# Two weight pieces on ACT's queue, norms applied by GpSimd, two batches ranked at once, and new instruction lists

## The chip, the cores and the metric

The kernel runs on all 8 cores of one Trainium2 chip. Each core works on 8 of the 64 batches, with no exchange between cores. The time is device microseconds (us) of the slowest core. Engines are named PE (matmul; PEld is its weight load), DVE (vector), ACT (scalar), POOL (GpSimd) and SP (which only issues DMAs here).

## The reference

`x` is 64 batches of 64 tokens of width 128. Four blocks are added to it in turn, each fed a layer norm of the running `x`:

```python
x = x + L0_xattn(ctx_1024, norm(x), ...)     # 16 heads of 64, keys from [ctx; norm(x)], softmax over 128
x = x + L0_ffn(norm(x), ...)                 # 8 experts; each takes its best 16 tokens of a batch, silu MLP
x = x + L1_xattn(norm(x), ctx_1024, ...)     # 16 heads of 8, mask, softmax over 64, times a given probability
x = x + L1_ffn(norm(x), ...)                 # 16 experts, the best 2 per token, plus a shared one
```

In the second block `probs = softmax(x @ choice_w.T)` and `top_k(probs^T, 16)` picks tokens per expert and batch. The kernel turns this into a one-hot matrix: it ranks the tokens of each expert, numbers the chosen ones ("place"), and compares the numbers with slots.

## The kernel before

A core holds its 512 tokens as 4 tiles of 128 rows (2 batches each). The first block is a pipeline over 16 "slots" (`pc`, one batch and 8 heads each); the other three blocks run for two halves of 2 tiles, 0 and 1, which overlap: expert choice (`ec0`, `ec1`), masked scores and outputs (`as`, `ao`), gate-up and mixture (`mg`, `mx`). Each engine has one list in `ORDER`, written out by a planner: words such as `ec1:9` call step 9 of that stage for that engine, strictly in this order. An engine that waits for a semaphore holds up all that stands behind it in its list. A word `idle2:3` on PE stands for 3 matmuls on a tile of zeros, which keep PE busy where the planner saw a gap.

The start-up (`st`) decides when the first scores (`pc:0`, line 401) can begin. SP issues all loads in one queue, in `load_inputs`: half of `kv` (256 KB), then `wqk` in 4 pieces of 384 KB with the small `cols` (73 KB, the identity matrix among it) behind the first, then `wv`, the other half of `kv` and the rest. On PE the steps are the warm-up and 5 zero matmuls (`st:0`, `idle0:5`), the fold of piece 0 (`st:1`, line 370), the transposes of the normed `kv` (`st:3`, line 382), the folds of pieces 1, 2 and 3 (`st:2`, `st:9`, `st:10`), and between them four query matmul groups (`st:5` to `st:8`, line 335). DVE norms `kv` (lines 563 to 578), POOL takes the power.

`Norm` is used between blocks (`norm2` before `ec`, `norm3` before `as`, `norm4` before `mx`). DVE takes statistics and adds epsilon (lines 159 to 166), POOL takes the power (`rstd`, line 170), and DVE applies it (`z`, line 175), two instructions of 128x128. PE transposes `z` at lines 865, 1086 and 1451.

In `Choice`, step 9 of DVE ranks: the probabilities of a half are transposed to 16 rows (2 tiles by 8 experts) by 128 tokens (2 batches of 64), and `max`, which finds the 8 largest of a row, and `match_replace` run for each of the 2 batches, twice; then `taken`, a running sum `count` and their product `place` go over all 128 columns.

## Time and profile before

| | |
|---|---|
| median of 3 runs | 161.61 us (161.51 to 164.69) |
| the profiled execution, as timed | 163.17 us |
| its span on the slowest core (core 5), first to last instruction | 160.6 us |
| spans of all 8 cores | 158.1 to 160.6 us |
| granted TensorE clock, all cores | 1.000 |

The span leaves out some 2.6 us around the first and last instruction. All times below count from the start of a core's own span.

### The profile page before, as it was taken

To read this page: it belongs to the slowest core of one execution; us is meant where nothing else is said; L and a number is where in the kernel's file an instruction comes from. 1 tells how busy PE (TensorE), PEld (TensorE's weight loads), DVE (VectorE), ACT (ScalarE), POOL (GpSimd) and SP (SyncE) were. 2 spreads that over 40 slices of the span, in tenths; PEclk is the share of its full clock that TensorE was granted. 3 is DMA by queue.
4 is the path that set the end of the run, shared out by engine and by line. 5 is a ranking of instruction groups with operands and counts; after the bars stand their busy time and mean duration, and the time that the engine had idled before them with its cause. 6 is when DMAs were issued, how large, how long until landed. Compare 5 with 4: busy or idle time off the path is not lost.

```text
span 160.6 us, 4660 instructions; the slowest of 8 cores (158.1 to 160.6 us)
## 1 busy us (share of the span) xinstructions
PE 147.5 (92%) x1446; PEld 117.5 (73%) x1446; DVE 103.8 (65%) x318; ACT 87.4 (54%) x317; POOL 49.7 (31%) x73
## 2 busy tenths in 40 slices
PE   5869899999999999999999789999896899999993
PEld 1238799999979898868997434774463578998992
DVE  1266899775826547787125884189769887857582
ACT  3015546769449683865492126993581973167320
POOL 1020313555225227555601770305428041100000
PEclk9999999999999999999999999999999999999999
DMA  3999995000000000000005970000000000000001
GB/s 68 167 291 377 278 321 210 4 4 0 4 0 0 6 2 6 0 0 4 0 4 191 221 163 5 4 0 0 4 2 0 0 4 2 2 0 4 0 0 65
DMA packets 3814, 9.69 MB, mean 60 GB/s; under 512 B 720, under 2 KB 1360, under 8 KB 3536
## 3 DMA queue, kind: packets, MB, share of 16 engines
q1 hardware_dynamic: 3792, 9.41, 20.8%
q8 instruction: 12, 0.20, 0.5%
q14 instruction: 10, 0.08, 0.2%
HBM read 9.15 MB, written 0.26 MB: 59 GB/s over the span
## 4 chain that ended last, share of the span: by engine, by line
PE 66%; DVE 10%; ACT 8%; issue 7%; DMA 4%; POOL 1%; DVEq 1%; ACTq 0%; POOLq 0%
PE bank L401 9%; PE bank L1372 8%; PE bank L335 6%; PE bank L346 6%; ACT at_exp L1134 5%; PE bank L1441 5%; PE bank L429 5%; PE bank L444 5%; PE bank L415 4%; DMA kv<-in_kv 4%; PE bank L1220 2%; PE bank L809 2%; DVE norm_z L175 2%; PE bank L1491 1%; PE bank L1234 1%
## 5 line engine op out<-in xcount | busy, mean ns | idle before, releaser
L646 POOL TENSOR_TENSOR pc_probs<-pc_exp,pc_exp_rsum 128x512 f32<-128x512 f32 x16 | 16.6, 1040 | 29.0 <-PE bank L415 17.9
L487 ACT ACTIVATE pc_exp<-bank,pc_neg_max 128x128 f32<-128x128 f32 x64 | 22.7, 376 | 5.3 <-DVE pc_neg_max L602 4.1
L401 PE MATMUL bank<-pc_kvT,pc_q 128*128 128x128 f32 x128 | 17.1, 278 | 0.5 <-DVE pc_q L522 0.5
L401 PEld LDWEIGHTS bank<-pc_kvT,pc_q 128*128 128x128 f32 x128 | 15.7, 191 | 1.0 <-issue 0.7
L522 DVE COPY pc_v<-bank 128x512 f32<-128x512 f32 x16 | 11.0, 685 | 6.9 <-PE bank L346 6.9
L498 ACT ACTIVATE pc_probsT<-bank 128x512 f32<-128x512 f32 x16 | 9.6, 603 | 10.3 <-PE bank L415 10.3
L1134 ACT ACTIVATE at_exp<-bank,at_neg_max 128x64 f32<-128x64 f32 x48 | 13.2, 332 | 3.3 <-DVE at_neg_max L1146 3.3
L487 ACT ACTIVATION_READ_ACCUMULATOR pc_exp<-bank,pc_neg_max 128x1 f32 x64 | 13.8, 216 | 0.0
L1382 ACT ACTIVATE mg_silu<-bank 128x256 f32<-128x256 f32 x18 | 6.8, 385 | 11.7 <-PE bank L1372 6.6
L602 DVE TENSOR_REDUCE pc_neg_max<-bank 128x4 f32<-128x512 f32 x16 | 11.0, 688 | 3.2 <-PE bank L401 3.1
L170 POOL TENSOR_TENSOR norm_rstd<-norm_vareps,minus_half 128x2 f32<-128x2 f32 x6 | 4.2, 705 | 23.7 <-DVE norm_vareps L166 23.7
L809 PE MATMUL bank<-zero 128*128 128x512 bf16 x39 | 11.4, 401 | 0.0
L429 PEld LDWEIGHTS bank<-pc_probsT,pc_v 128*64 128x64 f32 x256 | 8.1, 138 | 2.3 <-issue 1.9
L415 PE MATMUL bank<-cols,pc_probs 128*128 128x128 f32 x64 | 9.7, 276 | 0.0
L335 PE MATMUL bank<-pc_kvT_hi,pc_A_hi 128*128 128x256 f32 x32 | 9.6, 300 | 0.0
L429 PE MATMUL bank<-pc_probsT,pc_v 128*64 128x64 f32 x256 | 9.2, 225 | 0.4 <-ACT pc_probsT L498 0.4
L1441 PE MATMUL bank<-wd,mx_hid 128*128 128x128 f32 x64 | 9.4, 276 | 0.1
L522 DVE COPY pc_q<-bank 128x512 f32<-128x512 f32 x12 | 8.1, 681 | 2.1 <-PE bank L335 2.1
L335 PE MATMUL bank<-pc_kvT_lo,pc_A_hi 128*128 128x256 f32 x32 | 9.0, 282 | 0.0
L335 PE MATMUL bank<-pc_kvT_hi,pc_A_lo 128*128 128x256 f32 x32 | 9.0, 282 | 0.0
L1102 PE MATMUL bank<-kv_keys_by_pair,at_queries 128*128 128x512 f32 x16 | 8.7, 624 | 0.3 <-ACT at_queries L1116 0.2
L1556 DVE TENSOR_TENSOR mx_hid<-bank,mg_prod 128x256 f32<-128x256 f32 x16 | 6.6, 420 | 3.1 <-PE bank L1491 2.8
(188 smaller groups left out, 383.8 us busy)
## 6 DMA issues: line engine op xcount, KB each, us to landing
w<-in_w SPq DMA_DIRECT2D x2, 1024.0 KB, 13.5
wqk<-in_wqk SPq DMA_DIRECT2D x4, 384.0 KB, 9.3
wg<-in_wg SPq DMA_DIRECT2D x1, 576.0 KB, 5.0
wu<-in_wu SPq DMA_DIRECT2D x1, 576.0 KB, 9.0
wd<-in_wd SPq DMA_DIRECT2D x1, 576.0 KB, 10.9
kv<-in_kv SPq DMA_DIRECT2D x2, 256.0 KB, 8.3
wv<-in_wv SPq DMA_DIRECT2D x1, 512.0 KB, 11.1
wout<-in_wout SPq DMA_DIRECT2D x1, 512.0 KB, 10.4
```

What stands on the lines that cost most here:

```text
L335: mm = pe.matmul(bank[:, e * 256:(e + 1) * 256], w[:, h, :], x[:, lat[0], lat[1]], start=(n == 0), stop=(n == 2))
L401: mm = pe.matmul(bank[c % 2][:, k * P:(k + 1) * P], self.q[:, b, h:h + 2, :], self.kvT[:, b, :], start=True, stop=True)
L415: mm = pe.transpose(self.t_bank(t)[:, k * P:(k + 1) * P], self.pn[t % 2][:, k, :], G["ident"])
L429: mm = pe.matmul(bank[4][e * DH0:(e + 1) * DH0, at:at + S], self.v[i % 4][:, (2 * k + e) * DH0:(2 * k + e + 1) * DH0], self.pT[i % 4][:, k ...
L487: e = act.activation(self.ex[i][:, k, :], bank[i][:, k * P:(k + 1) * P], ACT.Exp, bias=self.nmax[i][:, k:k + 1], scale=-1.0, accum_out=sel ...
L522: dve.tensor_copy(dst, src).then_inc(self.s_vc if kind == "v" else self.s_q_dve, 1)
L602: dve.tensor_reduce(self.nmax[c % 2][:], bank[c % 2][:].rearrange("p (k j) -> p k j", k=4), AX, ALU.min).then_inc(self.s_mx, 1)
L646: pool.tensor_tensor(self.pn[n % 2][:], self.ex[n % 2][:], self.rz[n % 2][:].unsqueeze(2).to_broadcast((P, 4, P)), ALU.mult).then_inc(self ...
L809: pe.matmul(self.bank[:], zero[:, 0:P], zero[:], start=True, stop=True)
L1134: e = act.activation(self.ex[i][:, j, :], bank[i][:, j * S:(j + 1) * S], ACT.Exp, bias=self.nmax[i][:, j:j + 1], scale=-1.0, accum_out=Non ...
L1372: mm = pe.matmul(bank[:, i * HT * P:(i + 1) * HT * P], w[name][:, cols], z[:], start=(n == 0), stop=(n == 2))
L1441: mm = pe.matmul(self.total[:, t * D:(t + 1) * D], hid[:, t * P:(t + 1) * P], self.G["wd"][:, m, :], start=(m == 0 and t == 0), stop=(m == ...
```

## The change

Pieces 1 and 3 of `wqk` are issued by ACT, as its first two instructions, and no longer by SP. `apply` of every norm runs on POOL as two `tensor_scalar`, right behind POOL's own power, or a few steps later. For the ranks the probabilities of a half are laid out by two matmuls as 48 rows by 64 tokens (batch 0 in rows 0 to 15, batch 1 in rows 32 to 47), so that one `max` and one `match_replace` serve both batches; `place` adds 16 for the second batch from a constant column `skip`, and goes back through two matmuls. `taken`, `count` and `place` become a step of their own, the statistics of `norm3` and `norm4` too, and the mixture's ranks are cut differently into steps. All five lists are new.

```diff
-        self.ones = self.sb("ones", [HT * E0, P])
+        self.ones = self.sb("ones", [48, S])
+        self.skip = self.sb("slots_of_first_batch", [48, 1])
         self.zero = self.sb("zero", [P, 512], BF16)
         self.scratch = self.sb("tables", [P, 8])
-        self.in_resid, self.s_ones = self.sem("in_resid"), self.sem("s_ones")
+        self.in_resid, self.s_ones, self.s_skip = self.sem("in_resid"), self.sem("s_ones"), self.sem("s_skip")
...
-    def apply(self, dve):
-        dve.wait_ge(*self.s_rs.at(1))
+    def apply(self, pool):
+        pool.wait_ge(*self.s_rs.at(1))
         for k in range(HT):
-            dve.scalar_tensor_tensor(self.z[:, k, :], self.x(k), self.mv[:, k, 0:1],
-                                     self.rstd[:, k:k + 1].to_broadcast((P, D)), ALU.subtract, ALU.mult
-                                     ).then_inc(self.s_z.sem, 1)
+            pool.tensor_scalar(self.z[:, k, :], self.x(k), self.mv[:, k, 0:1], self.rstd[:, k:k + 1], ALU.subtract,
+                               ALU.mult).then_inc(self.s_z.sem, 1)
...
     def scalar_start(self, act, k):
         G = self.G
         if k == 0:
+            for r in (1, 3):
+                G.load(act, "wqk", r, slice(2 * r, 2 * r + 2))
...
+        if k == 23:
+            dve.memset(G.skip[0:32, :], 0.0).then_inc(G.s_skip, 1)
+            dve.memset(G.skip[32:48, :], float(K0)).then_inc(G.s_skip, 1)
...
-            pe.transpose(self.small[0:self.R, self.PT:self.PT + P], self.probs[:].rearrange("p t e -> p (t e)"), ident
-                         ).then_inc(self.s_pt.sem, 1)
+            for b in range(2):
+                rows = slice(b * S, (b + 1) * S)
+                mm = pe.matmul(self.small[32 * b:32 * b + self.R, self.PT:self.PT + S],
+                               self.probs[rows].rearrange("p t e -> p (t e)"), ident[rows, rows], start=True, stop=True)
+            mm.then_inc(self.s_pt.sem, 1)
         if k == 10:
-            pe.wait_ge(*self.s_v.at(11))
-            pe.transpose(self.small[:, self.PL:self.PL + self.R], self.place[:], ident[0:self.R, 0:self.R]).then_inc(self.s_pl.sem, 1)
+            pe.wait_ge(*self.s_v.at(7))
+            for b in range(2):
+                rows = slice(32 * b, 32 * b + self.R)
+                mm = pe.matmul(self.small[b * S:(b + 1) * S, self.PL:self.PL + self.R], self.place[rows],
+                               ident[rows, rows], start=True, stop=True)
+            mm.then_inc(self.s_pl.sem, 1)
...
-        if k == 1:
-            self.norm2.apply(dve)
...
-            src = self.small[0:R, self.PT:self.PT + P].rearrange("p (b s) -> p b s", b=2)
+            src = self.small[0:48, self.PT:self.PT + S]
             for r in range(K0 // 8):
-                for b in range(2):
-                    dve.max(self.best[r][:, b, :], src[:, b, :]).then_inc(self.s_v.sem, 1)
-                dve.wait_ge(*self.s_v.at(4 * r + 2))
-                for b in range(2):
-                    dve.match_replace(self.left[r][:, b, :], self.best[r][:, b, :], src[:, b, :], -1.0
-                                      ).then_inc(self.s_v.sem, 1)
-                dve.wait_ge(*self.s_v.at(4 * r + 4))
-                src = self.left[r]
-            dve.tensor_scalar(self.taken[:], self.left[1][:].rearrange("p b s -> p (b s)"), -1.0, None, ALU.is_equal
-                              ).then_inc(self.s_v.sem, 1)
+                dve.max(self.best[r][:], src).then_inc(self.s_v.sem, 1)
+                dve.wait_ge(*self.s_v.at(2 * r + 1))
+                dve.match_replace(self.left[r][:], self.best[r][:], src, -1.0).then_inc(self.s_v.sem, 1)
+                dve.wait_ge(*self.s_v.at(2 * r + 2))
+                src = self.left[r][:]
+        if k == 23:
+            dve.tensor_scalar(self.taken[:], self.left[1][:], -1.0, None, ALU.is_equal).then_inc(self.s_v.sem, 1)
             dve.wait_ge(G.s_ones, 1)
-            dve.wait_ge(*self.s_v.at(9))
+            dve.wait_ge(G.s_skip, 2)
+            dve.wait_ge(*self.s_v.at(5))
 
             dve.tensor_tensor_scan(self.count[:], G.ones[:], self.taken[:], 0.0, ALU.mult, ALU.add).then_inc(self.s_v.sem, 1)
-            dve.wait_ge(*self.s_v.at(10))
-            dve.tensor_tensor(self.place[:], self.count[:], self.taken[:], ALU.mult).then_inc(self.s_v.sem, 1)
+            dve.wait_ge(*self.s_v.at(6))
+            dve.scalar_tensor_tensor(self.place[:], self.count[:], G.skip[:, 0:1], self.taken[:], ALU.add, ALU.mult
+                                     ).then_inc(self.s_v.sem, 1)
...
+        if k == 24:
             for t in range(HT):
                 self.norm3.stats(dve, t, self.s_x.at(1))
             for t in range(HT):
                 self.norm3.mean_var(dve, t)
-        if k == 22:
-            self.norm3.apply(dve)
 
     def gpsimd(self, pool, k):
         if k == 0:
             self.norm2.power(pool)
+        if k == 1:
+            self.norm2.apply(pool)
         if k == 12:
             pool.wait_ge(*self.s_oh.at(HT))
             pool.tensor_tensor(self.ohg[:], self.oh[:], self.probs[:].unsqueeze(3).to_broadcast((P, HT, E0, SLOTS)),
                                ALU.mult).then_inc(self.s_ohg.sem, 1)
         if k == 21:
             self.norm3.power(pool)
+        if k == 22:
+            self.norm3.apply(pool)
...
+        if k == self.LAST + 2:
...
-        if k == self.LAST + 1:
-            self.norm4.apply(dve)
 
     def gpsimd(self, pool, k):
         if k == self.LAST:
             self.norm4.power(pool)
+        if k == self.LAST + 1:
+            self.norm4.apply(pool)
...
+        if k == 7:
             dve.wait_ge(*self.s_sm.at(5))
...
     "tensor": (
-        "st:0 idle0:5 st:1 idle2:2 st:3 st:2 idle5:3 st:9 st:5:8 st:10 pc:0 pc:7 pc:1 pc:5 pc:12 st:4 pc:8 "
...
-        "pc:129 ec0:14:15 pc:137 ec0:16:18 idle0:4 ec0:20 ec1:2 kv:1 ec1:4 kv:2 idle2:2 as0:0 ec1:8 as0:2 idle7:5 "
-        "as0:4 idle7:1 ec1:10 idle7:3 ec1:12 as0:9 idle6:1 as0:14 ec1:14:16 ao0:0 ec1:17:18 ao0:4 ec1:20 ao0:2 "
-        "as0:19 idle5:1 ao0:6 ao0:8 as1:0 idle7:2 as1:2 ao0:12 ao0:10 as1:4 ao0:14 as1:9 ao0:16 idle0:4 ao1:0 "
-        "as1:14 as1:19 mx0:0 ao1:4 ao1:2 mx0:2 idle0:5 mg0:0 ao1:8 ao1:6 mg0:3 ao1:12 mx0:9 ao1:10 mg0:6 "
...
+        "st:0 idle0:5 st:1 st:3 idle2:3 st:2 idle5:2 st:5:6 st:9 st:7:8 st:10 idle4:1 pc:0 pc:7 pc:1 pc:5 pc:12 "
+        "pc:8 st:4 pc:19:20 pc:14:16 pc:26 pc:33 pc:21 pc:34 pc:40 pc:23 pc:28 pc:30 pc:35 pc:31 pc:47 pc:37 "
...
+        "pc:121 pc:109 ec0:14 pc:129 ec0:15:16 pc:137 ec0:17:18 idle0:4 ec0:20 ec1:2 kv:1 ec1:4 kv:2 idle2:3 "
+        "as0:0 ec1:8 idle2:1 as0:2 idle7:5 as0:4 ec1:10 as0:9 ec1:12 idle6:6 ao0:0 ec1:14:18 as0:14 ec1:20 ao0:2 "
+        "ao0:4 as0:19 idle5:2 ao0:6 idle5:1 as1:0 ao0:8 as1:2 ao0:12 ao0:10 as1:4 ao0:14 as1:9 ao0:16 idle0:4 "
+        "ao1:0 as1:14 as1:19 mx0:0 ao1:4 ao1:2 mx0:2 idle0:4 ao1:6 mg0:0 ao1:8 mg0:3 idle6:1 ao1:12 ao1:10 mx0:9 "
...
     "scalar": (
-        "st:0:2 st:5 st:3:4 st:7 st:13 st:9 st:14 st:10 st:8 st:15:16 st:6 pc:0 pc:5 st:11:12 pc:19 pc:7 pc:16 "
...
+        "st:0:2 st:5 st:3:4 st:7 st:13:14 st:8:10 st:15:16 st:6 pc:0 pc:5 pc:7 st:11:12 pc:19 pc:14 pc:16 pc:21 "
...
     "vector": (
...
-        "ec0:0:1 pc:71 pc:91 pc:78 ec0:5 pc:98 pc:85 ec0:7 pc:105 pc:92 ec0:9 pc:99 pc:112 ec0:11 pc:106 ec0:13 "
-        "pc:109 pc:137 ec0:17 ec1:0:1 ec0:21 kv:1 ec1:5 ec0:22 ec1:7 kv:2 ec1:9 as0:5 ec1:11 as0:10 as0:8 ec1:13 "
...
+        "pc:81 ec0:0 pc:64 pc:84 pc:71 pc:91 pc:78 pc:98 ec0:5 ec0:7 pc:85 pc:105 pc:92 ec0:9 pc:112 ec0:23 pc:99 "
+        "ec0:11 pc:106 ec0:13 pc:109 pc:137 ec1:0 ec0:17 ec0:21 ec0:24 kv:1 ec1:5 ec1:7 kv:2 ec1:9 ec1:23 as0:5 "
+        "ec1:11 as0:10 as0:8 ec1:13 ao0:1 ec1:17 as0:13 as0:15 ec1:21 ec1:24 ao0:3 ao0:5 as0:20:21 as0:18 ao0:9 "
...
     "gpsimd": (
-        "st:0:1 st:5 st:2 pc:7 mx1:0 pc:14 pc:21 st:6 pc:28 pc:35 pc:42 pc:49 pc:56 pc:63 kv:2:3 pc:70 pc:77 "
-        "ec0:0 pc:84 kv:0 pc:91 pc:98 pc:105 kv:1 pc:112 kv:4 ec0:12 kv:5:7 mx0:0 ec1:0 ec0:21 kv:8 mw:0 kv:9 "
-        "as0:0 mw:1 as0:8 ec1:12 as0:13 ec1:21 mw:2 as0:18 as0:23 as1:0 mw:3 ao0:16 as1:8 mw:4 mw:6 as1:13 as1:18 "
-        "mw:5 mw:7 as1:23 ao1:16 "
+        "st:0:1 st:5 st:2 pc:7 pc:14 pc:21 pc:28 pc:35 mx0:0 st:6 pc:42 pc:49 kv:0 pc:56 pc:63 kv:1 pc:70 kv:2 "
+        "pc:77 kv:3:4 ec0:0:1 pc:84 pc:91 kv:5 pc:98 kv:6 pc:105 pc:112 ec0:12 kv:7 ec1:0 kv:8 ec1:1 ec0:21:22 "
+        "as0:0 mx1:0 kv:9 ec1:12 mw:0 mw:6 as0:8 mw:7 mw:1:2 as0:13 ec1:21:22 mw:3 as0:18 mw:4 as0:23 ao0:16 "
+        "as1:8 ao0:17 as1:13 as1:18 mw:5 as1:0 as1:23 ao1:16:17 "
...
     for r in range(FOLDS):
-        G.load(sp, "wqk", r, slice(2 * r, 2 * r + 2))
+        if r % 2 == 0:
+            G.load(sp, "wqk", r, slice(2 * r, 2 * r + 2))
```

## Rows read from the trace of the kernel before

**Rows 1.** The page, part 1: busy time, share and instructions of each engine.

```profile
PE 147.5 (92%) x1446; PEld 117.5 (73%) x1446; DVE 103.8 (65%) x318; ACT 87.4 (54%) x317; POOL 49.7 (31%) x73
```

**Rows 2.** Whom PE waited for from 58 to 130 us: total, times, longest.

```profile
PE bank L1451 <- DVE norm_z L175: 1.3, 1, 1.3
PE bank L1086 <- DVE norm_z L175: 0.7, 1, 0.7
...
PE bank L875 <- DVE ec_probs L981: 0.6, 1, 0.6
...
PE bank L879 <- DVE ec_place L1002: 0.4, 1, 0.4
```

**Rows 3.** Line 809 from 18 to 158 us: duration in ns, min/median/max.

```profile
L809 PE MATMUL bank<-zero x29: 376/379/390, 85.4 to 156.4; 128*128 128x512 bf16 x29
```

**Rows 4.** Chain of waits of cores 5, 4 and 2: start, us, what.

```profile
core 5 of [0, 1, 2, 3, 4, 5, 6, 7], span 160.6 us
...
1.07 5.98 DMA kv<-in_kv
...
17.99 2.02 PE bank L401 x16
...
core 4 of [0, 1, 2, 3, 4, 5, 6, 7], span 158.9 us
...
2.45 7.56 DMA wqk<-in_wqk
...
16.47 2.02 PE bank L401 x16
...
core 2 of [0, 1, 2, 3, 4, 5, 6, 7], span 158.1 us
...
15.60 2.02 PE bank L401 x16
```

**Rows 5.** Core 4 by stretches: each engine's busy us, clock, DMA share, GB/s.

```profile
2.00:8.00 6.00, 5.90 (x18) 2.08 (x18) 2.26 (x12) 0.74 (x2) 1.01 (x1) 1.00 0.90 180
8.00:9.00 1.00, 1.00 (x12) 0.69 (x10) 0.39 (x2) 0.48 (x2) 0.00 (x0) 1.00 0.99 252
9.00:10.00 1.00, 0.40 (x4) 0.16 (x2) 0.99 (x3) 0.18 (x1) 0.00 (x0) 1.00 1.03 283
```

**Rows 6.** Timeline of core 4, PE's first fold and the transposes.

```profile
7.71 0.71 PE L370 MATMUL bank<-wqk 64*128 64x128 f32 x8
...
8.80 0.60 PE L382 MATMUL bank<-cols,kv 128*128 128x128 f32 x4
```

**Rows 7.** Timeline of core 5, PE's transposes and the first query matmul.

```profile
10.66 1.07 PE L382 MATMUL bank<-cols,kv 128*128 128x128 f32 x4 [1.02 <-DVE kv L578]
...
13.71 0.38 PE L335 MATMUL bank<-pc_kvT_hi,pc_A_hi 128*128 128x256 f32 x1
```

**Rows 8.** Lines 175 and 783: duration of one in ns, min/median/max.

```profile
L175 DVE SCALAR_TENSOR_TENSOR norm_z<-resid,norm_meanvar,norm_rstd x12: 331/350/1133, 62.1 to 139.7; 128x128 f32<-128x128 f32 x12
...
L783 POOL TENSOR_SCALAR kv_wo<-aw,cols x2: 380/380/381, 63.9 to 64.2; 128x128 f32<-128x128 f32 x2
```

**Rows 9.** Timeline of core 5, second half's ranks, first half's `norm4`.

```profile
93.24 0.35 DVE L988 MAX8 ec_best<-bank 16x8 f32<-16x64 f32 x2
...
96.13 0.28 DVE L1002 TENSOR_TENSOR ec_place<-ec_count,ec_taken 16x128 f32<-16x128 f32 x1
...
120.97 0.71 POOL L170 TENSOR_TENSOR norm_rstd<-norm_vareps,minus_half 128x2 f32<-128x2 f32 x1 [3.67 <-DVE norm_vareps L166]
...
122.41 1.38 DVE L175 SCALAR_TENSOR_TENSOR norm_z<-resid,norm_meanvar,norm_rstd 128x128 f32<-128x128 f32 x2
```

**Rows 10.** Timeline of core 5, ACT's table loads and one step behind them.

```profile
104.06 1.28 ACT L1134 ACT_TABLE_LOAD   x1
...
106.38 0.60 ACT L952 ACTIVATE ec_y<-bank 128x512 f32<-128x512 f32 x1
...
128.73 1.28 ACT L1382 ACT_TABLE_LOAD   x1
```

## What is expected of the change

> **What bounds the kernel now.** I read the page first. PE is busy 92% of the span [rows 1], so the question is which idle time of PE the change can take away. I then read the chain of waits of each core, from its first instruction to the first scores at line 401. On the eight cores the scores begin between 15.60 us (core 2) and 17.99 (core 5); span less that start is 142.5 on core 2, 142.4 on core 4 and 142.6 on core 5, and between 142.4 and 142.7 on all [rows 4]. The whole difference between cores is therefore made by loads in the first 18 us, and the rest is one fixed schedule of about 142.6 us. On core 5 the chain begins with a late `kv` (5.98 us to land); on core 4, and on most others, with piece 1 of `wqk`, which landed at 10.01 [rows 4].
>
> The profiled execution took 163.17 us, that is 160.6 of span and 2.6 around it. With 2.6 around it, the median of 161.61 is 159.0 of span, which means first scores at 16.4 on the slowest core, as on core 4 here. So the profile shows a late core that the median run doesn't have, and I work from a start at 16.4 plus 142.6 plus 2.6.
>
> Third, I read PE's waits. After the start they are few and name their causes: 1.3 us and 0.7 for `z` of a norm, 0.6 for the probabilities that are ranked, 0.4 for `place` [rows 2]. Beside them PE runs 29 matmuls on zeros [rows 3], idle time in another form; a later end of a chain that these cover costs nothing.
>
> **The norms.** DVE's `z` takes 331 to 1133 ns a tile, 350 in the median, and POOL's like operation at line 783 took 380 [rows 8]. So two tiles on POOL are 0.76 us against 0.70: no gain in work. The gain is in the queue. `rstd` of `norm4` was done at 121.68, but `z` began at 122.41 behind other work of DVE and took 1.38 for two tiles [rows 9]. In the new list POOL has one short copy (step 8 of `as1`) between power and apply, so I expect `z` at about 122.8 in place of 123.8: 1.0 us of PE's wait of 1.3. For `norm3` of the first half the wait of 0.7 should go, but the new list puts one zero matmul more ahead of it, so 0.5. What it costs: POOL is held 0.76 longer six times. For `norm2` of the first half this stands ahead of `pc:84`, a softmax step that PE's transposes wait for; I put 0 to 0.7 on it and take 0.1, because PE transposed something else at that place. POOL's new list also moves its preparation of keys and the fill of the values forward between softmax steps; POOL is busy 31% of the span [rows 1], and I put 0 to 0.5 on that and take 0.
>
> **The ranks.** From the first `max` to the end of `place` the second half takes 93.24 to 96.41, 3.17 us [rows 9]. Half of the `max` and `match_replace` instructions go, and the three operations behind them run over 64 columns and not 128; I estimate 1.0 us less, bounds 0.5 to 1.5. The two matmuls in place of one transpose, at two places in each half, and the two fills of the new column (on DVE during the first block) I cost at 0.1 in sum. The new wait of DVE for the column ends during the first block, long before `place`; only `count` and `place` stand behind it. PE's waits of 0.6 and 0.4 depend on this chain, and so does DVE's next work, the row minimum of the first scores.
>
> **The lists.** They decide what is kept. The lists have 31 zero matmuls after the start against 29, at most 0.4 each [rows 3], so nothing is saved there, and up to 0.8 is lost if they no longer cover a gap. In the stretch from 91 to 107 us the second scores now go ahead of the gather of `ec1`, and DVE's second row minimum comes sooner. But PE's next block waits for ACT: the output step at line 952 came at 106.38, behind exponentials and a table load of 1.28 [rows 10], all of which stay. Following the queues there, I expect that step 0.7 to 0.8 us earlier. Around `norm4` the 1.0 us is cut again by ACT: the gate-up stage's first activation stands behind another table load, at 128.73 [rows 10], that can move only as far as the last exponential of the second half, some 0.6. So I take 0.8 + 0.6 = 1.4 us for all after the start. The bounds are 0 (each gain is turned into another wait) and 3.0 (all four waits [rows 2]).
>
> **The two pieces on ACT's queue.** Removed from SP: two issues of some 0.4, so that all behind them, from `wv` on, is issued 0.8 sooner. They hid behind data that was late anyway: on core 4 the DMA engines were 88% busy or more from 2 us on (0.90, 0.99, 1.03 [rows 5]). What moves is the order of bytes. ACT issues pieces 1 and 3 at about the time at which SP issues `kv` and piece 0. ACT's table load and first exponential stand behind these two issues and have until 8 us, so that costs nothing there. But the fold of piece 0 is still PE's first step, the transposes stand behind it, and both need SP's queue. On core 4 the fold began at 7.71 and the transposes took 0.60 from 8.80 [rows 6]. The bounds:
> - Below: nothing of SP's is delayed. Fold at 7.71, 0.71 long, transposes at once (the two zero matmuls between are gone), done at 9.02.
> - Above: both queues get equal turns up to `cols`, so 713 KB of SP's take as long as 1,426 KB. Core 4 had moved 1,080 KB by 8 us, 1,332 by 9, and 283 a us after that [rows 5], so 9.3. Landing lags: piece 1 and all ahead of it are 1,097 KB, moved at 8.1, and it landed at 10.0, 1.9 later. That gives 11.3 for the fold and 12.6 for the end of the transposes.
> - Taken: `kv` is issued first and keeps a lead, and piece 0 finishes beside piece 1. Then 1,024 KB precede it, nearly as many as preceded piece 1's landing at 10.0; but piece 1 takes its turns partly after it, so I go two thirds of the way from 7.7 to 10.0. Fold at 9.3, transposes done at 10.6.
>
> From the end of the transposes to the first query matmul core 5 took 1.98 us (11.73 to 13.71), and from there to the scores 4.28 (17.99) [rows 4, 7]. Both stay, but in the new list a fold (0.71) goes between the second and third query group; 0.4 of it shows, as before the last query copy was held back by DVE's remainders of the same fold. So 6.66 in sum: scores at 15.7, 17.3 or 19.3, against 16.4. The start costs 0.8 (from a gain of 0.7 to a loss of 2.8).
>
> **The sum.** 161.61 - 1.4 + 0.8 = 161.0 us, no change that a measurement of this kernel can tell (about 2%, 3.2 us).
>
> **The rivals.** First, the queue helps: SP's pieces are hardly delayed, because the engines' slow start (180 GB/s on average up to 8 us, against 283 at 9 to 10 [rows 5]) leaves room for a second queue. Then piece 1, the head of the chain on most cores, is off the path: a gain of 0.7 with 1.4 to 3.0 behind it, 159.5 to 157.9. For it speaks that piece 1 ends the wait on most cores; against it, that the engines are already busy.
>
> Second, and slower: equal turns. `kv` waits for piece 1, and piece 0 and `cols` for piece 3, which nobody needs until 14 us. It gives 161.6 + 2.8 - 1.4 = 163.0, and 164.4 with nothing gained behind; a core as late as core 5, by 1.5 us, would pass 165. From a fold of piece 0 after about 9.9 on, the loss at the start is larger than the 1.4 behind it. The Trainium skill, page "DMA: Bandwidth & Descriptors", section "Queues, rings and completion order", says that each DMA engine takes turns between the queues it has work for; and the section "Issuing engines are not separate DMA queues" says that issuing from several engines saves only sequencer time. By that rule this rival is what happens at the start; no row here shows two queues at work.
>
> Third, it doesn't do what it says after the start: `z` on POOL is no sooner and the lists give the ranks' time back as zero matmuls. Then 161.6 + 0.8 = 162.4.
>
> **How the numbers follow.** Forecast 0.42, the queue helps 0.30, equal turns 0.20, nothing after the start 0.08. The range goes from 158.0 (nearly the end of the first rival) to 164.0 (most of the second) and leaves out about 0.2. About half of the first rival lies under 158.4, so faster by over 2%: 0.16; somewhat under half of the second, with a late core, over 164.8: 0.09; within 2%: 0.75.
>
> **What would show it.** Line 370's first fold on each core: at 9.3 by the forecast, 7.7 by the first rival, past 10.5 by the second. The first scores at 17.3, and span less that start at 141.2. PE's wait for `z` at line 1451 under 0.4, at 1086 none; place ready some 2.2 us after the first `max`. Wrong would be a start that moves by over 2 us either way, or a rest still at 142.6.

## The result and the profile after

The changed kernel takes 168.66 us in the median (168.51 to 168.84) against 161.93 for the kernel before in the same series: a ratio of 1.040, with a 95% interval from 1.033 to 1.047. It is slower by 6.7 us. 161.0 had been forecast, and the range ended at 164.0. Some executions of a kernel run in a slower state; medians and ranges here are of all executions, ratios of those without it.

Span less first scores, the measure taken from [rows 4], splits the loss. On the eight cores the scores begin between 19.0 and 22.5 us (median 20.8; before 15.6 to 18.0, median 16.6), and the rest is 144.3 to 144.6 us (before 142.4 to 142.7). So 4.2 us are lost in the start and 1.8 behind it. The slowest core, 5, is the one whose scores begin last.

The page of the changed kernel on core 5: busy time by engine (compare [rows 1]), TensorE's granted clock in 40 slices, and the two DMA queues with what they moved.

```profile
PE 150.3 (90%) x1461; PEld 119.5 (72%) x1461; DVE 99.5 (60%) x296; ACT 87.3 (52%) x317; POOL 58.9 (35%) x85
...
PEclk9985899999999999999999999999999999999999
...
q1 hardware_dynamic: 3504, 8.63, 17.6%
q10 hardware_dynamic: 288, 0.79, 2.3%
```

POOL has 9 us more and DVE 4 less, which is mostly the norms' move. q10 is ACT's queue with its two pieces. The clock row has a dip in the third to fifth slice that the kernel before doesn't have.

PE's first fold on core 5 in the kernel before:

```profile
8.39 0.72 PE L370 MATMUL bank<-wqk 64*128 64x128 f32 x8 [0.81 <-DMA wqk<-in_wqk]
```

The timeline of PE on the same core in the changed kernel, the steps of [rows 6, 7], and from its chain the first `kv` and the scores, as in [rows 4].

```profile
11.01 0.81 PE L370 MATMUL bank<-wqk 64*128 64x128 f32 x8 [4.58 <-DMA wqk<-in_wqk]
12.37 1.22 PE L382 MATMUL bank<-cols,kv 128*128 128x128 f32 x4 [0.55 <-DVE kv L583]
...
16.43 0.78 PE L335 MATMUL bank<-pc_kvT_hi,pc_A_hi 128*128 128x256 f32 x1
```

```profile
1.06 7.67 DMA kv<-in_kv
...
22.50 2.02 PE bank L401 x16
```

The same core by stretches; the column behind POOL's is the granted clock, as in [rows 5].

```profile
8.00:10.00 2.00, 0.00 (x0) 0.00 (x0) 1.07 (x7) 0.00 (x0) 0.00 (x0) 1.00 0.95 315
10.00:12.00 2.00, 0.81 (x8) 0.55 (x8) 0.60 (x5) 0.09 (x1) 1.04 (x1) 0.88 1.05 326
12.00:14.00 2.00, 1.63 (x6) 1.06 (x7) 1.63 (x6) 0.57 (x2) 0.00 (x0) 0.50 1.02 380
14.00:16.00 2.00, 2.00 (x12) 0.99 (x10) 0.99 (x3) 0.42 (x1) 0.00 (x0) 0.50 1.03 313
16.00:18.00 2.00, 2.00 (x10) 1.64 (x9) 1.21 (x3) 0.66 (x2) 0.00 (x0) 0.50 0.93 281
18.00:20.00 2.00, 2.00 (x19) 1.74 (x18) 0.69 (x1) 0.78 (x2) 0.00 (x0) 0.92 0.98 285
```

Two things are to be seen. The fold waits 4.58 us for piece 0. And behind that wait PE works at a clock of 0.50 (the lower level, 1.2 GHz) until some 18 us: from the end of the transposes (13.59) to the first query matmul it takes 2.84 us and from there to the scores 6.07, where [rows 4, 7] had 1.98 and 4.28. In 8.00:10.00 the clock is still at 1.00 while PE stands idle; from 12 us on, with PE at work again, it is at 0.50.

Where the bytes went: issues on core 5 of the changed kernel, KB each and median us to landing.

```profile
wqk<-in_wqk ACTq DMA_DIRECT2D x2, 384.0 KB, 8.8
wqk<-in_wqk SPq DMA_DIRECT2D x2, 384.0 KB, 9.9
...
cols<-in_cols SPq DMA_DIRECT2D x1, 73.5 KB, 9.5
```

ACT's pieces, which nobody needs first, land as soon as SP's, which TensorE needs first. Over the eight cores piece 0 landed between 8.5 and 11.1 us: 1.9 to 4.5 after piece 1, and 0.3 to 1.1 before piece 3.

Behind the start, PE's waits from 58 to 160 us on core 5, in place of those of [rows 2].

```profile
PE bank L1464 <- POOL norm_z L176: 1.3, 2, 0.7
PE bank L1477 <- DVE mx_weight_parts L1561: 1.1, 1, 1.1
PE bank L870 <- POOL norm_z L176: 0.9, 2, 0.7
PE bank L1098 <- POOL norm_z L176: 0.9, 2, 0.6
```

The waits for the probabilities and for `place` are gone; the one for `z` of `norm4` (now line 1464) is as long as before, but in two parts, one for each tile; two waits for other `z` and a wait for the mixture's weights have come. The price of `z` on POOL, beside [rows 8]:

```profile
L176 POOL TENSOR_SCALAR norm_z<-resid,norm_meanvar,norm_rstd x12: 783/792/797, 66.0 to 145.9; 128x128 f32<-128x128 f32 x12
```

And DVE, then POOL, at the wait for the weights, same core.

```profile
134.81 1.02 DVE L1557 TENSOR_TENSOR mx_weight<-mx_left,mx_probs 128x32 f32<-128x32 f32 x1
135.94 0.57 DVE L1559 CAST mx_weight_parts<-mx_weight 128x32 fp32r<-128x32 f32 x1
136.62 0.19 DVE L1561 TENSOR_TENSOR mx_weight_parts<-mx_weight,mx_weight_parts 128x32 f32<-128x32 f32 x1
```

```profile
134.79 1.00 POOL L1338 TENSOR_TENSOR mw_wu_low<-wu,mw_wu_high 128x384 fp32r<-128x384 f32 x1 [0.15 <-POOL mw_wu_high L1336]
135.75 0.72 POOL L1185 TENSOR_TENSOR resid<-resid,rows 128x256 f32<-128x256 f32 x1
```

A product of 32 columns took 1.02 us, from the start to the end of POOL's subtraction; the third line, of the same size, took 0.19. The cast ended, too, with POOL's next operation.

### The profile page after: what moved, and what is told of

It is laid out like the page before. It is cut to its first block, busy times and chain, and to the rows that moved or that the text cites. A ratio compares the mean times of both kernels' runs of the same rounds, so it can differ in the third digit from the quotient of the medians.

```text
span 166.8 us, 4682 instructions; the slowest of 8 cores (163.6 to 166.8 us)
## 1 busy us (share of the span) xinstructions
PE 150.3 (90%) x1461; PEld 119.5 (72%) x1461; DVE 99.5 (60%) x296; ACT 87.3 (52%) x317; POOL 58.9 (35%) x85
## 4 chain that ended last, share of the span: by engine, by line
PE 66%; DVE 11%; issue 9%; POOL 6%; DMA 5%; DVEq 1%; ACT 1%; POOLq 1%; ACTq 0%
PE bank L401 8%; PE bank L335 8%; PE bank L346 6%; PE bank L1385 5%; DMA kv<-in_kv 5%; PE bank L444 4%; PE bank L429 4%; PE bank L1454 3%; PE bank L415 3%; PE bank L1114 3%; PE bank L814 3%; POOL norm_z L176 3%; PE bank L910 2%; PE bank L930 2%; POOL norm_rstd L171 2%
## 5 line engine op out<-in xcount | busy, mean ns | idle before, releaser
L401 PEld LDWEIGHTS bank<-pc_kvT,pc_q 128*128 128x128 f32 x128 | 15.8, 191 | 1.1 <-issue 0.5
L1395 ACT ACTIVATE mg_silu<-bank 128x256 f32<-128x256 f32 x18 | 6.6, 383 | 12.6 <-PE bank L1385 6.3
L489 ACT ACTIVATION_READ_ACCUMULATOR pc_exp<-bank,pc_neg_max 128x1 f32 x64 | 13.1, 205 | 0.0
L814 PE MATMUL bank<-zero 128*128 128x512 bf16 x42 | 12.5, 410 | 0.0
L335 PE MATMUL bank<-pc_kvT_hi,pc_A_hi 128*128 128x256 f32 x32 | 10.3, 322 | 0.0
L176 POOL TENSOR_SCALAR norm_z<-resid,norm_meanvar,norm_rstd 128x128 f32<-128x128 f32 x12 | 9.4, 792 | 0.7 <-POOL norm_rstd L171 0.7
```

The source lines that it names most:

```text
L176: pool.tensor_scalar(self.z[:, k, :], self.x(k), self.mv[:, k, 0:1], self.rstd[:, k:k + 1], ALU.subtract, ALU.mult).then_inc(self.s_z.sem, 1)
L335: mm = pe.matmul(bank[:, e * 256:(e + 1) * 256], w[:, h, :], x[:, lat[0], lat[1]], start=(n == 0), stop=(n == 2))
L401: mm = pe.matmul(bank[c % 2][:, k * P:(k + 1) * P], self.q[:, b, h:h + 2, :], self.kvT[:, b, :], start=True, stop=True)
L489: e = act.activation(self.ex[i][:, k, :], bank[i][:, k * P:(k + 1) * P], ACT.Exp, bias=self.nmax[i][:, k:k + 1], scale=-1.0, accum_out=sel ...
L814: pe.matmul(self.bank[:], zero[:, 0:P], zero[:], start=True, stop=True)
```

## The experiments

Each run is given with its ratio to the kernel before in its own series, the first scores (median of the eight cores) and the rest (span less first scores). On most cores of one run the rest agrees within 0.1 to 0.4 us, so it tells apart what the whole time can't; a few cores of runs 2, 4, 7, 10 and 11 have 0.4 to 1.2 more. The expectations of the first four runs call it theory A that ACT's queue lengthens the start and `z` on POOL the rest.

**1. All four pieces on SP's queue, all else as changed.**

```
-            for r in (1, 3):
-                G.load(act, "wqk", r, slice(2 * r, 2 * r + 2))
...
-        if r % 2 == 0:
-            G.load(sp, "wqk", r, slice(2 * r, 2 * r + 2))
+        G.load(sp, "wqk", r, slice(2 * r, 2 * r + 2))
```

> The changed kernel with all four wqk pieces on SP's queue again, lists and all else as changed. Theory A (two separate losses: the two queues share the engines and let PE go cold, some 4.2 us at the start; z on POOL, 0.79 a tile, some 1.8 us after it): first scores back at 16 to 17, median 164 to 165, span less that start still 144.3. Theory B (the new lists lose the time, at the start by the later folds and behind it by the new order): first scores at 19 or later, median 167 to 169.

Measured: 164.80 us, ratio 1.012 (1.005 to 1.020). Scores at 15.8, rest 144.3 to 144.6. The whole loss of the start is gone, the rest is what it was. On core 5 of this run:

```profile
wqk<-in_wqk SPq DMA_DIRECT2D x4, 384.0 KB, 6.5
...
kv<-in_kv SPq DMA_DIRECT2D x2, 256.0 KB, 6.2
cols<-in_cols SPq DMA_DIRECT2D x1, 73.5 KB, 4.3
```

`cols` lands in 4.3 us in place of 9.5.

**2. `z` back on DVE, ACT's queue kept.** In the lists, the steps for `z` stand in DVE's list near the places that they had before.

```
-            pool.tensor_scalar(self.z[:, k, :], self.x(k), self.mv[:, k, 0:1], self.rstd[:, k:k + 1], ALU.subtract,
-                               ALU.mult).then_inc(self.s_z.sem, 1)
+            dve.scalar_tensor_tensor(self.z[:, k, :], self.x(k), self.mv[:, k, 0:1],
+                                     self.rstd[:, k:k + 1].to_broadcast((P, D)), ALU.subtract, ALU.mult
+                                     ).then_inc(self.s_z.sem, 1)
```

> The changed kernel with z applied by DVE again, as one step of DVE's new list each, where it had a place before; ACT's queue kept. Theory A: first scores still at 19 to 22, span less that start 141 to 142.6, median 165 to 167. Theory B: span less that start stays at 144, median 168 to 169.

Measured: 169.09 us, ratio 1.039 (1.031 to 1.046). Scores at 21.0; rest 144.0 to 144.2 on five cores and 145.1 to 145.3 on three, on which the granted clock fell to 0.53 to 0.62 for some 4 us between 114 and 122 us. Missed: with `z` taken off POOL the rest is hardly shorter. Run 4 shows what stands in its place.

**3. ACT's queue alone, in the kernel before.** The edit is the reverse of that of run 1.

> The kernel before with one edit, pieces 1 and 3 on ACT's queue. Theory A: piece 0's fold at 9 to 11 and not 7.7, a granted clock of 0.5 for some us behind it, first scores at 19 to 21, median 165 to 167, span less that start 142.6. Theory B: within 1 us of the kernel before.

Measured: 166.85 us, ratio 1.027 (1.022 to 1.032). Scores between 17.3 and 21.2, median 19.2; rest 142.4 to 142.6, as before. So the queue by itself makes the start late and touches nothing else. In the time, which hangs on the slowest core, it costs 4.5 us (162.31 for the kernel before in this series). On the median core it costs 2.6 and not 4.2, although the transposes end as late as in the changed kernel (12.3 and 12.4 us in the median). On three cores (0, 2 and 4) the granted clock stayed at 1.00, and the scores came 8.2 to 8.8 us after the first fold; on the five where it fell to 0.50 they came 9.3 to 10.7 after it. In the changed kernel it fell on all eight. The other 1.6 us of the median core came only with the new start list beside the queue; that list alone costs nothing (run 8). Why the clock fell on more cores with it isn't shown.

**4. Both undone: pieces on SP, `z` on DVE; ranks and lists are left.**

> The changed kernel with both undone: only the ranks of two batches at once and the new lists are left. Theory A: both losses gone, first scores at 16 to 17, span less that start 141 to 142.6, median 160 to 162. Theory B: most of the loss is still there, median 165 to 168.

Measured: 165.78 us, ratio 1.018 (1.011 to 1.026). Scores at 16.2, rest 144.0 to 145.0. Missed again. Two of PE's waits, and two rows of DVE, on core 6 of this run; run 2 has the same waits:

```profile
PE bank L1242 <- DVE ao_probsT L1276: 1.8, 1, 1.8
PE bank L1476 <- DVE mx_weight_parts L1560: 1.1, 1, 1.1
```

```profile
109.13 0.76 DVE L176 SCALAR_TENSOR_TENSOR norm_z<-resid,norm_meanvar,norm_rstd 128x128 f32<-128x128 f32 x2 [0.74 <-POOL norm_rstd L171]
109.81 0.68 DVE L1276 TENSOR_TENSOR ao_probsT<-bank,gpT 128x512 f32<-128x512 f32 x1
```

The wait of 1.8 us comes with the edit itself: at the place that `z` of `norm3` got in DVE's list, DVE waits 0.74 for POOL's power and works 0.76 ahead of the product `ao_probsT`, which PE needs. Run 1 has no wait for this product at that place. So these two runs put a new loss where the old one was, and don't price `z` on POOL. The wait of 1.1 us for the weights, for which `z` on POOL isn't to blame, is in both and in run 1; it led to the rows of DVE and POOL shown above.

**5. Run 1 with POOL clear of the weights.** One edit in POOL's list, which moves the split of the up weights (`mw:5`) and the addition to the residual (`as1:0`) ahead:

```
-        "as1:8 ao0:17 as1:13 as1:18 mw:5 as1:0 as1:23 ao1:16:17 "
+        "as1:8 ao0:17 as1:13 mw:5 as1:0 as1:18 as1:23 ao1:16:17 "
```

> The changed kernel with all four pieces on SP's queue, and in GpSimd's list the split of the up weights (step mw:5) and the addition to the residual (as1:0) moved ahead of as1:18, into time in which GpSimd idles; no other engine's order is changed. Theory C (a clash): span less first scores is 144.4 and not 142.5 because VectorE's product mx_weight, two operands in SBUF, waits for GpSimd's subtraction (1.03 us in place of 0.19), and the cast behind it for the addition (0.57 in place of 0.13). With GpSimd idle there both are short, TensorE's wait of 1.1 us for mx_weight_parts goes, and the rest is 143.3 to 143.5; about 163.7 us. Theory O (the order): the new lists put the weights late, whatever GpSimd does; the product stays near 1 us, the rest at 144.4 and the time at 164.8.

Measured: 163.43 us, ratio 1.001 (0.997 to 1.005). Rest 143.1 to 143.4: 1.1 us less. Theory C holds. DVE's order is the same as in run 1, and the product is short (core 6):

```profile
128.51 0.19 DVE L1555 TENSOR_TENSOR mx_weight<-mx_left,mx_probs 128x32 f32<-128x32 f32 x1
128.80 0.18 DVE L1557 CAST mx_weight_parts<-mx_weight 128x32 fp32r<-128x32 f32 x1
```

The Trainium skill, page "SBUF — State Buffer", section "Who interferes with whom", says that a VectorE instruction with two inputs in SBUF and a GpSimd instruction that reads SBUF contend, and that the second to issue blocks until the first is finished. The trace agrees: 1.02 us beside POOL, 0.19 without it.

**6. `z` on POOL alone, in the kernel before**, each step right behind POOL's power. The edits in DVE's and in POOL's list for the first half's `norm2` (the others are alike):

```
-        "ec0:0:1 pc:71 pc:91 "
+        "ec0:0 pc:71 pc:91 "
...
-        "ec0:0 pc:84 kv:0 "
+        "ec0:0:1 pc:84 kv:0 "
```

> The kernel before with z of the norms on GpSimd right behind its power, and nothing else of the change. By the prediction's step z of norm4 is ready 1.0 us sooner and of norm3 0.5 sooner: rest 141.5 to 142.0. Theory C: z takes 0.79 us a tile on GpSimd and so 1.58 for two, it begins some 0.7 sooner than on VectorE and ends 0.5 sooner; what GpSimd did at that time (the split of the gate weights) comes later and may meet VectorE's next operations with two operands in SBUF: rest 142.0 to 142.7. A rival: the norms on GpSimd are what lengthens the rest by themselves, 143.5 or more.

Measured: 165.49 us, ratio 1.020 (1.013 to 1.027). Rest 146.3 to 146.5, 3.8 more than before; missed by all but the last rival. PE's waits on core 5:

```profile
PE bank L1450 <- POOL norm_z L175: 1.5, 2, 0.9
PE bank L1085 <- POOL norm_z L175: 1.4, 2, 1.0
PE bank L864 <- POOL norm_z L175: 1.2, 2, 0.6
PE bank L878 <- DVE ec_place L999: 1.0, 1, 1.0
PE bank L414 <- POOL pc_probs L645: 0.8, 1, 0.8
```

The waits for `z` are 4.1 in sum; in [rows 2] two of them are 2.0. `pc_probs` is what stood behind `z` in POOL's queue. This step, which the prediction counted as a gain of 1.5, is a loss of 3.8 in the lists of before; with the ranks and the new lists (run 1) the rest is 2.0 shorter than here.

**7. The ranks alone, in the kernel before.** The diff's edits of the ranks, and in DVE's list the steps that they need (`ec0:9 ec0:23` for `ec0:9`).

> The kernel before with the ranks of two batches at once (its memsets, its four small matmuls in place of two transposes) and nothing else of the change, steps in the order of the lists before. Both theories: the chain from the first max to place is 1 us shorter, TensorE's waits of 0.6 and 0.4 shrink, the four matmuls cost 0.4 more than the two transposes: rest 141.8 to 142.5, about 161.5 us. A rival (the ranks' new matmuls hold TensorE up): rest 143 or more.

Measured: 163.32 us, ratio 1.009 (1.006 to 1.011). Rest 142.9 to 143.0 on six cores, 0.4 more than before, and 144.1 to 144.2 on two. Half a miss: the chain is shorter, but the time isn't. PE's wait for `place` is gone and its wait for `z` of `norm3` has grown from 0.7 to 1.1 us, so that the waits' sum is the same; and the new matmuls cost PE time. In this run the next matmul begins 0.22 us after the first of the four records, at each of the four places; after the transposes of the kernel before it began 0.12 to 0.16 us later (core 5). That is 0.34 in sum.

**8. The new lists of the start block alone, in the kernel before.**

```
-        "st:0 idle0:5 st:1 idle2:2 st:3 st:2 idle5:3 st:9 st:5:8 st:10 pc:0 "
+        "st:0 idle0:5 st:1 st:3 idle2:3 st:2 idle5:2 st:5:6 st:9 st:7:8 st:10 idle4:1 pc:0 "
```

> The kernel before with the changed kernel's lists for the start block alone (TensorE, ScalarE and VectorE up to the first step of the next block), all pieces on SP's queue. If the order of the start is what brought the first scores from 16.5 to 15.7 us in the run with one queue, they come at 15.7 here too and the rest stays at 142.5: 161.0 us or a little less, 0.7 us under the kernel before. A rival: the pieces landed sooner in that run by chance, scores at 16.5 and no change.

Measured: 162.85 us, ratio 1.005 (1.001 to 1.008). Scores at 16.0 (15.7 to 17.0), rest 142.6. No gain in the time. Runs with the old start list had medians of 15.6 to 16.1 (runs 6, 7 and 9), so the earlier scores of run 1 don't come from its list: the rival holds.

**9. The kernel before with POOL clear of `z`.**

```
-        "as1:0 mw:3 ao0:16 as1:8 mw:4 mw:6 as1:13 as1:18 "
+        "as1:0 mw:3 mw:4 mw:6 ao0:16 as1:8 as1:13 as1:18 "
```

> The kernel before with one edit in GpSimd's list: the split of the gate weights and the cast behind it (steps mw:4 and mw:6) go ahead of the power of the first half's norm4, into 3.6 us in which GpSimd idles; in the kernel before they run while VectorE works on z. Theory C (VectorE's operations with two operands in SBUF and GpSimd's hold each other up): z's two tiles take 0.7 us in place of 1.39, TensorE's wait of 1.3 for z falls to 0.6, and the rest from 142.5 to 141.8 to 142.0; about 161.4 us in a series in which the kernel before takes 162.0. A rival (the second tile of z was late for another reason, a wait for the first one, say): z stays at 1.39 and the rest at 142.5.

Measured: 161.38 us, ratio 0.995 (0.993 to 0.998). Rest 141.8 to 141.9. On core 6 the two tiles took 0.65 us, and the wait fell to 0.5:

```profile
120.11 0.65 DVE L175 SCALAR_TENSOR_TENSOR norm_z<-resid,norm_meanvar,norm_rstd 128x128 f32<-128x128 f32 x2
```

```profile
PE bank L1451 <- DVE norm_z L175: 0.5, 1, 0.5
```

So the 1.38 us of [rows 9] and the 1133 ns of [rows 8] were this same clash, to be seen in the trace of before: on core 5 the long tile ran from 122.66 to 123.79, beside POOL's split of the gate weights from 122.66 to 123.65.

**10. Two columns in GpSimd's scalings, in the kernel before.**

```
-                pool.tensor_scalar(self.wo[:, jj, :], G["aw"][:, 3, :], G.col(f"jj{jj}"), 1.0, ALU.mult, ALU.mult
+                pool.tensor_scalar(self.wo[:, jj, :], G["aw"][:, 3, :], G.col(f"jj{jj}"), G.col(f"jj{jj}"), ALU.mult, ALU.mult
```

> The kernel before; GpSimd's two scalings by a column (of wo, 128x128, and of the keys by pair, 128x512) multiply by the column twice, two column operands in place of a column and a constant; the columns hold zeros and ones, so that the result is the same. If the second column operand is what makes z take 0.79 us a tile on GpSimd where the prediction took 0.38 from the scaling of wo, that scaling goes from 0.38 to some 0.79. If not (z's operand or place is the cause), it stays at 0.38.

Measured in one execution, on core 4: 460 ns in place of 380.

```profile
L783 POOL TENSOR_SCALAR kv_wo<-aw,cols x2: 459/460/462, 62.8 to 63.2; 128x128 f32<-128x128 f32 x2
```

The second column is 0.08 of the 0.41 us that had to be explained.

**11. The changed kernel with TensorE kept at work in the start.**

```
-        "st:0 idle0:5 st:1 st:3 idle2:3 "
+        "st:0 idle0:20 st:1 st:3 idle2:3 "
```

> The changed kernel with 20 matmuls on zeros in place of 5 ahead of the first fold, so that TensorE works while it waits for the pieces. Theory: of the 4.2 us by which the first scores are later, 1.5 to 2.5 are work at a granted clock of 0.50 behind the wait; here the clock stays at 1.00, the first scores come at 19.0 to 20.3 (the late pieces alone) on cores that had 20.4 to 22.5, and the time is 166.5 to 167.5. A rival: the loss is the pieces' arrival alone and the clock costs nothing, or the added matmuls end later than the pieces land: scores at 20.5 to 22.5 as in the changed kernel.

Measured: 166.04 us, ratio 1.024 (1.020 to 1.029). Scores at 18.1 to 20.1, median 19.3; rest 144.2 to 144.6 on seven cores. The granted clock on core 5 is 1.00 in every stretch:

```profile
10.00:12.00 2.00, 2.00 (x18) 1.15 (x17) 1.72 (x6) 0.75 (x3) 0.00 (x0) 1.00 0.95 333
```

So, by the medians of one execution each, some 1.5 of the 4.2 us of the start are the clock, and some 2.7 the late pieces.

**12. The changed kernel, ACT's loads behind the landing of `kv`.**

```
+            G.wait(act, "kv", 0)
             for r in (1, 3):
```

> The changed kernel, in which ScalarE waits for the first piece of kv to land ahead of its two loads. Theory (the two queues share the engines, and what TensorE needs first comes later): kv lands at 4 to 4.5 us again and not at 5 to 8.8, the fold of piece 0 begins at 8 to 9, the scores come at 17 to 18.5; the rest stays at 144.4: 164.5 to 166. A rival (a second queue costs as such, whenever it starts): no better than the changed kernel, scores at 19 to 22.5.

Measured: 170.26 us, ratio 1.049 (1.044 to 1.054). A miss, and an instructive one. `kv` landed at 4.1 to 4.5 on seven cores, and the folds of piece 0 began at 6.4 to 8.7, as forecast or sooner; but the scores came at 21.2 to 24.5; the rest stays at 144.3 to 144.6. On core 3 PE now waits for piece 1:

```profile
6.36 0.71 PE L370 MATMUL bank<-wqk 64*128 64x128 f32 x8
...
15.66 1.22 PE L370 MATMUL bank<-wqk 64*128 64x128 f32 x8 [5.88 <-DMA wqk<-in_wqk]
```

```profile
wqk<-in_wqk SPq DMA_DIRECT2D x2, 384.0 KB, 4.8
wqk<-in_wqk ACTq DMA_DIRECT2D x2, 384.0 KB, 12.0
```

The queue that started second needed 12.0 us for pieces of the size that SP's queue had in 4.8. The rival (a second queue costs whenever it starts) fits the time; the rows give the reason: the last piece that TensorE needs sets the start, and beside a queue that SP had filled for 3.4 us, the pieces issued at 4.50 came late. Equal turns of the two queues don't give this: while ACT's first piece (384 KB) took from 4.50 to 15.52, three of SP's loads of 1,152 KB together landed between 7.88 and 12.32 (piece 2, `wv`, the second half of `kv`). What set these shares isn't shown.

**13. Four forms of `z` on GpSimd**, at lines 178, 180, 182 and 184; the first three leave out a part of the norm.

```
+            if "2" in self.tag:
+                pool.tensor_scalar(z, x, mean, rstd, ALU.mult, ALU.mult).then_inc(done, 1)
+            elif "3" in self.tag:
+                pool.tensor_scalar(z, x, mean, 1.0, ALU.subtract, ALU.mult).then_inc(done, 1)
+            elif self.half == 0:
+                pool.tensor_scalar(z, x, rstd, 1.0, ALU.mult, ALU.mult).then_inc(done, 1)
+            else:
+                pool.tensor_scalar(z, x, mean, rstd, ALU.subtract, ALU.mult).then_inc(done, 1)
```

> The changed kernel with all pieces on SP's queue, in which GpSimd's z leaves out parts of the norm so that its forms can be priced side by side: in norm2 x times the mean times rstd (two columns, no subtraction), in norm3 x minus the mean times a constant (one column), in norm4 of the first half x times rstd times a constant (one column, no subtraction), in the second half as it was. A tile of z took 0.79 us where the scaling of wo by a column took 0.38, and by two 0.46. If the subtraction is dear, norm3 stays near 0.79 and norm2 falls to 0.46, norm4's first half to 0.38. If each column that sits in a tile of its own costs a fetch, norm2 stays near 0.79 and the two forms with one column fall to 0.4 to 0.6. If it is the source or the place (the residual, other work beside it), all stay near 0.79.

Measured in one execution, groups of core 5 (busy us, mean ns):

```profile
L180 POOL TENSOR_SCALAR norm_z<-resid,norm_meanvar 128x128 f32<-128x128 f32 x4 | 2.8, 717 | 0.3 <-POOL norm_rstd L171 0.3
...
L178 POOL TENSOR_SCALAR norm_z<-resid,norm_meanvar,norm_rstd 128x128 f32<-128x128 f32 x4 | 1.7, 442 | 0.2 <-POOL norm_rstd L171 0.2
...
L184 POOL TENSOR_SCALAR norm_z<-resid,norm_meanvar,norm_rstd 128x128 f32<-128x128 f32 x2 | 1.6, 790 | 0.2 <-POOL norm_rstd L171 0.2
...
L182 POOL TENSOR_SCALAR norm_z<-resid,norm_rstd 128x128 f32<-128x128 f32 x2 | 0.7, 374 | 0.0
```

The subtraction makes it: 0.72 with it and one column, 0.44 without it and with two.

**14. Run 5 with an addition in place of the subtraction.**

```
+            dve.tensor_scalar(self.neg[:], self.mv[:, :, 0], -1.0, None, ALU.mult).then_inc(self.s_ve.sem, 1)
...
-                pool.tensor_scalar(self.z[:, k, :], self.x(k), self.mv[:, k, 0:1], self.rstd[:, k:k + 1], ALU.subtract,
+                pool.tensor_scalar(self.z[:, k, :], self.x(k), self.neg[:, k:k + 1], self.rstd[:, k:k + 1], ALU.add,
```

> The run in which GpSimd was clear of the weights (all pieces on SP's queue), with z on GpSimd as x plus a negated mean, times rstd: an addition in place of the subtraction, for one small operation more on VectorE behind each mean. The run with four forms had 0.72 us a tile with the subtraction and one column, 0.44 without it and with two. If the subtraction alone is dear, z takes 0.45 a tile, TensorE's waits for z (1.3, 0.9 and 0.9, in two each) fall to some 0.7, 0.4 and 0.4, and the rest from 143.3 to 142.2 to 142.8. If addition is as dear, z stays at 0.79 and the rest at 143.3 to 143.5.

Measured: 160.48 us, ratio 0.983 (0.978 to 0.989). Rest 140.6 to 140.8, a larger gain than expected. On core 6 a tile takes 0.45 us and the waits for `z` are nearly gone:

```profile
L178 POOL TENSOR_SCALAR norm_z<-resid,norm_negmean,norm_rstd x12: 441/447/449, 60.6 to 137.2; 128x128 f32<-128x128 f32 x12
```

```profile
PE bank L1464 <- POOL norm_z L178: 0.3, 1, 0.3
...
PE bank L1098 <- POOL norm_z L178: 0.2, 1, 0.2
```

**15. The addition with the change's own POOL list**, that is run 14 without the edit of run 5.

> The changed kernel with all pieces on SP's queue and the addition in place of the subtraction in z, GpSimd's list as the change has it (its split of the up weights behind as1:18). If the clash with VectorE's product of the weights is a loss of its own, the product stays at 1 us, TensorE waits 1 us for mx_weight_parts, and the rest is 1.1 longer than with GpSimd clear: 141.5 to 142.0. If the clash came from the late z alone, or is covered once z is early, the rest is 140.5 to 141.0 as with GpSimd clear.

Measured: 161.48 us, ratio 0.993 (0.990 to 0.997). Rest 141.8 to 142.0. The product of the weights again takes 1.03 us and PE waits 1.1 for it: the clash is a loss of its own.

**16. Run 14 once more, beside run 15.**

> The fastest version so far once more, beside the run above on the same chip and with more rounds: all pieces on SP's queue, GpSimd clear of the weights, z by an addition. Rest 140.5 to 140.8; a ratio to the kernel before of 0.98 to 0.99.

Measured: 160.51 us, ratio 0.989 (0.984 to 0.994). Rest 140.7 to 140.9.

The four runs make a table of the rest, all with the pieces on SP's queue:

| rest, us | POOL's list as changed | POOL clear of the weights |
|---|---|---|
| `z` with the subtraction | 144.4 (run 1) | 143.3 (run 5) |
| `z` with the addition | 141.9 (run 15) | 140.7 (runs 14, 16) |

The two causes add: the subtraction costs 2.5 to 2.6 us, the clash 1.1 to 1.2. Without both, the norms on POOL, the ranks and the lists gain 1.8 on the 142.6 of before. Of this, 0.7 is to be had in the kernel before as well, by run 9's edit of POOL's list: beside a kernel before without its own clash the gain is 1.1. The fastest version is run 14's, 1.1 to 1.7% under the kernel before.

## Why the prediction was wrong

**What bounds the kernel.** That span less first scores is one schedule on all cores held before, after, and in the experiments. It is what made the two halves of the loss readable.

**The start.** Forecast +0.8, measured +4.2. Two steps of it failed. The first is the value taken between the bounds: "`kv` is issued first and keeps a lead, and piece 0 finishes beside piece 1". It finished beside piece 3, and `kv` reached DVE's first step at 6.3 us in the median in place of 4.6. The folds of piece 0 began at 8.6 to 11.2, median 10.1, between the 9.3 taken and the 11.3 as the end; the transposes ended at 12.4 in the median, where 10.6 was taken and 12.6 was the end. The second is the sentence on the path from the transposes to the scores, "Both stay" (1.98 and 4.28). They became 2.84 and 6.07 on core 5. PE, which in the kernel before waited 0.8 us ahead of the fold on that core, now waited 4.58 and then ran at half the clock; run 11, in which PE had work in that time, kept the clock at 1.00 and puts 1.5 us on it. No bound of the prediction had this term, so that its upper end for the scores, 19.3, is short of the median of 20.8 although the transposes, in the median, ended inside their bounds. The rival of equal turns is what happened to the pieces, and run 3 shows it alone: on its core 6 ACT's pieces landed in 8.6 us and SP's in 10.1. Its sign in the prediction, a fold past 10.5, came on three cores of eight, and its time, 163.0 to 164.4, lacked the clock. By the rule on turns of the Trainium skill, page "DMA: Bandwidth & Descriptors", section "Queues, rings and completion order", this was to be expected; here the trace agrees. With the second queue filled later (run 12) equal turns don't fit, and the measurement decides. The rival was given a chance of 0.20, too little: against it stood only the assumed lead.

**The norms.** Forecast a gain of 1.0 at `norm4` and 0.5 at `norm3`. The step that failed is the price, "two tiles on POOL are 0.76 us against 0.70", taken from the nearest row of POOL, line 783 [rows 8]. That row multiplies by one column; `z` subtracts one and multiplies by another, and took 0.79 a tile. The start in the queue was right: in the changed kernel `rstd` ended at 126.68 and `z` began at 126.91, behind one short copy. It was spent by the tiles: `z` ended 1.81 us behind `rstd`, where it had been 2.11. And the forecast's reason for the wait, DVE's other work, was only a part of it: run 9 left `z` on DVE, cleared POOL, and took 0.8 of PE's 1.3 us away. With the addition, at 0.45 a tile, the waits for `z` at 1464 and 1098 are 0.3 and 0.2, close to what the forecast had (under 0.4, and none).

**The ranks.** The chain from the first `max` to the end of `place` took 98.06 to 100.45 on core 5, 2.39 us in place of 3.17: 0.8 less where 1.0 was forecast. That the waits behind it would shrink held only in part. In run 7 the time moved to the wait for `z`, and the matmuls cost 0.34 in place of 0.1, so that the ranks alone gain nothing.

**The lists.** With the norms and the ranks, and with both causes of loss removed, they gain 1.8 in runs 14 and 16, where 1.4 was forecast. That the two are close is in part luck, as 0.7 of it is the clash of the kernel before. What the prediction's working left out is what a moved step meets on the other engine. "I put 0 to 0.5 on that and take 0" was said of POOL's preparation of keys and its fill of the values; for the splits of the weights, which moved too, it had no term. One of these met DVE's product of the weights and held it for 0.83 us, and PE for 1.1. The row that warned of it was in hand: `z` on DVE had a longest tile of 1133 ns beside a median of 350 [rows 8], and the prediction used it as a range of prices and didn't ask what the long one ran beside.

**The sum.** Rest: -1.8 for what the change is good for, +2.5 for the subtraction, +1.1 for the clash: +1.8. Start: +2.7 for the pieces and +1.5 for the clock: +4.2. That is 6.0 by the medians of the cores; the time hangs on the slowest core, whose scores begin 1.7 us after the median one in the changed kernel's profile, and it moved by 6.7 us. The losses, 2.5, 1.1 and 4.2, stand against a gain of 1.4 on which the forecast rested, and the chance for slower, 0.09, came from one rival alone.

## What to carry to other kernels

A price for an operation on another engine holds for the same operation only: an engine's row with a multiplication says little about a subtraction, and one run with the forms side by side tells it. A step that is put back on its old engine for a test needs a place in the list that costs nothing, or the run shows a new wait and not the price (runs 2 and 4). When a step is moved on GpSimd's queue, look up what VectorE does then with two operands in SBUF, and when a row's longest duration is three times its median, find what it ran beside. When the data that the first step needs are already late, a second queue doesn't bring them sooner; order the bytes, and keep TensorE at work while it waits.

## What the runs showed of the hardware

- On GpSimd a `tensor_scalar` of 128x128 took 0.37 us with a multiplication by one column, 0.44 by two, 0.45 with an addition and a multiplication, 0.72 with a subtraction of a column and a multiplication by a constant, and 0.79 with a subtraction and a multiplication by columns (runs 13 and 14). That the sign alone costs 0.34 us was not expected; why it does isn't shown.
- A VectorE product of 128x32 from two SBUF operands took 0.19 us alone and 1.02 to 1.03 beside a GpSimd operation of 1.00; a cast of that size took 0.18 and 0.57 (runs 5 and 15, and the changed kernel).
- In the changed kernel, on core 5, the granted clock fell from 1.00 to 0.50 behind PE's wait of 4.6 us for a piece, and came back at about 18 us. It fell in the middle of a kernel, too: in run 7, on core 3, to 0.63 from 92 to 94 us and 0.52 from 94 to 96, after PE had been idle for 1.7 of the 4 us ahead; the rest on that core was 1.2 longer than on six of the others. The idle time alone didn't decide it: on core 1 of the same run PE was idle as long in these 4 us, and the clock stayed at 1.00.
- With two queues at work from the start, pieces of the same size landed in about the same time on both (8.8 and 9.9 us). When the second queue got its pieces at 4.50 and 4.91, and the first its own at 1.50 and 2.44, the second's took 12.0 us and the first's 4.8 (run 12, core 3).
